# A quarter of a state-space scan's outer products on TensorE, and a quarter of its C products on GpSimd

**Trace summary.** One profiled execution on the slowest core, in us unless ns is written; L12 is line 12 of the kernel. 1 busy time (PEld: TensorE's weight loads), 2 busy tenths in 40 slices (PEclk: granted clock), 3 DMA queues, 4 the chain that ended last, 5 costly groups with the idle time before them and its releaser, 6 DMA issues.

```text
span 358.8 us, 5677 instructions
## 1 busy us (share of the span) xinstructions
PE 335.8 (94%) x2085; PEld 285.2 (79%) x2085; DVE 244.8 (68%) x399; ACT 183.1 (51%) x429; POOL 180.6 (50%) x146
## 2 busy tenths in 40 slices
PE   7899999999989999999999999999966887999996
PEld 6799999999968777677777667699965766889962
DVE  2837454856679868778785454664999999758820
ACT  4444533336366675476558746255999777030000
POOL 1364657579217763798399357790055777100000
PEclk9999999999999999999999999999989999999999
DMA  7734401200077359799947798994007000095000
GB/s 261 256 101 144 145 6 58 74 0 2 0 211 197 106 152 292 235 158 254 369 162 220 271 312 289 307 378 181 2 0 236 2 0 2 0 271 199 2 0 29
DMA packets 26253, 52.79 MB, mean 147 GB/s; under 512 B 3025, under 2 KB 18513, under 8 KB 25714
## 3 DMA queue, kind: packets, MB, share of 16 engines
q1 hardware_dynamic: 23920, 47.84, 43.2%
q10 hardware_dynamic: 2306, 4.59, 3.9%
HBM read 52.16 MB, written 0.26 MB: 146 GB/s over the span
## 4 chain that ended last, share of the span: by engine, by line
PE 74%; DVE 13%; issue 7%; DMA 2%; ACT 2%; POOL 1%; SPq 0%; DVEq 0%; ACTq 0%; POOLq 0%
PE bank L1003 16%; PE bank L1005 15%; PE bank L1004 15%; DVE dBu L931 8%; PE bank L1322 7%; PE bank L1039 4%; PE bank L1064 4%; PE bank L1303 3%; DMA w_raw<-in_wv 2%; PE bank L1028 2%; PE bank L1189 2%; PE bank L1198 1%; DVE dBu L938 1%; PE bank L1010 1%; PE bank L1105 1%
## 5 line engine op out<-in xcount | busy, mean ns | idle before, releaser
L855 DVE TENSOR_TENSOR PL<-bank,PH 128x512 fp32r<-128x512 f32 x68 | 46.4, 687 | 24.2 <-ACT bank L585 20.8
L584 ACT ACTIVATE PH<-bank 128x512 fp32r<-128x512 f32 x68 | 40.7, 599 | 42.7 <-PE bank L1005 42.6
L793 DVE TENSOR_REDUCE part_max<-bank 128x2 f32<-128x512 f32 (+1 forms) x72 | 44.0, 655 | 3.5 <-PE bank L1039 3.3
L498 POOL TENSOR_TENSOR dBu<-B_b,du 128x2048 f32<-128x2048 f32 x6 | 27.2, 4530 | 33.8 <-DVE dBu L938 33.8
L585 ACT ACTIVATE bank<-bank 128x512 f32<-128x512 f32 x68 | 40.3, 593 | 0.0
L1291 PE MATMUL bank<-dBu,ident 128*128 128x128 f32 x256 | 32.6, 287 | 8.1 <-DVE dBu L938 7.9
L1291 PEld LDWEIGHTS bank<-dBu,ident 128*128 128x128 f32 x256 | 31.0, 201 | 9.4 <-DVE dBu L938 9.0
L460 POOL TENSOR_SCALAR HH<-c_raw 128x1024 fp32r<-128x1024 f32 x7 | 19.4, 2772 | 34.6 <-PE bank L1005 21.7
L660 ACT ACTIVATE bank<-delta,a_par 128x127 f32<-128x127 f32 x112 | 33.1, 350 | 6.8 <-DVE dBu L931 6.7
L931 DVE TENSOR_TENSOR_SCAN dBu<-bank,dBu 128x1024 f32<-128x1024 f32 x14 | 31.3, 2271 | 0.0
L1003 PE MATMUL bank<-PH,VH 128*97 128x512 f32 (+1 forms) x70 | 30.0, 429 | 0.0
(11 more groups left out here) (174 smaller groups left out, 784.2 us busy)
## 6 DMA issues: line engine op xcount, KB each, us to landing
c_raw<-in_ctx SPq DMA_DIRECT2D x8, 512.0 KB, 4.5
w_gate<-in_gate_w SPq DMA_DIRECT2D x4, 896.0 KB, 6.2
w_up<-in_up_w SPq DMA_DIRECT2D x4, 896.0 KB, 10.0
w_raw<-in_wq SPq DMA_DIRECT2D x4, 768.0 KB, 4.9
WO<-in_wo SPq DMA_DIRECT2D x4, 768.0 KB, 10.5
w_dn<-in_down_w SPq DMA_DIRECT2D x3, 768.0 KB, 8.3
w_inu<-in_w_in ACTq DMA_DIRECT2D x1, 2048.0 KB, 13.9
w_out<-in_w_out SPq DMA_DIRECT2D x2, 768.0 KB, 6.2
```

The lines of the kernel that those rows point to most:

```text
L498: pool.tensor_tensor(dBu[i % 3][:], B_b[:], du[:, i:i + 1, :].to_broadcast([P, N, T]), ALU.mult).then_inc(q["dBu_pool"], 1)
L584: act.activation(PH[s % NP][:], scores[s % 3][:, :], ACT.Exp, scale=SCALE)
L793: last = dve.tensor_reduce(part_max[:, 2 * m:2 * m + 2, j], bk[:, 0:2 * w].rearrange("p (g t) -> p g t", g=2), AX_X, ALU.max)
L855: dve.tensor_tensor(PL[s % NP][:], scores[s % 3][:, :], PH[s % NP][:].bitcast(F32), ALU.subtract).then_inc(q["pl_ok"], 1)
```

**Old kernel.**

| | before |
|---|---|
| median of three runs | 361.39 us |
| profiled execution | 360.63 us |
| its span | 358.8 us |
| granted clock, mean | 0.995 |
| PE / DVE / ACT / POOL busy | 335.8 / 244.8 / 183.1 / 180.6 us |
| GpSimd's outer product, 16 states (L498) | 6 x 4530 ns |
| ScalarE's decays (L660) | 112 x 350 ns |

**Computes.**

```python
delta = softplus(dt @ Wdt.T + dt_bias)
def step(state, xs):
    d_t, B_t, C_t, u_t = xs
    dA = exp(d_t[..., None] * A)
    state = dA * state + (d_t * u_t)[..., None] * B_t[:, None, :]
    y_t = einsum('bdn,bn->bd', state, C_t)
    return (state, y_t)
...
y = ys + u * D_param
y = y * silu(gate)
return y @ W_out.T
```

**Modification.** For tiles 2 to 7, states 12 to 15 of the outer product are made by TensorE: `du` is transposed into PSUM (two tiles, then four), ScalarE copies it to `du_T`, and one product of `du_T` with four diagonal matrices of B (`b_diag`, made by GpSimd) fills bank 5. The scan of 16 states is 8 + 4 + 4 on these tiles; the last four read bank 5, and their decays lie in the second half of `dA0` in SBUF. GpSimd's outer product covers 12 states, and GpSimd multiplies states 12 to 15 of tiles 0 to 5 by C (states 8 to 15 of tile 6, as before). One load of a row of zeros and scales moves to after the scans, since its buffer is the half of `dA0`.

```diff
 SOFT = ((0, 1), (1, 4), (4, 8))
+NQ = 3 * N // 4
 DT_B_C = ((0, R), (R, R + N), (R + N, R + 2 * N))
...
         sig = at(vl_at + 20480, "sig", [P, DT, T])
+        b_diag = at(k_at + tail, "b_diag", [P, N - NQ, P])
+        du_T = at(k_at + tail + 2048, "du_T", [P, DT - 2, P])
         d_diag = at(kl_at + tail + D * 4, "d_diag", [P, DT, P])
...
             slots += [turn[i % len(turn)] for i in range(owner[:by_pool].count(h))]
-        slots += [1, 2] + list(range(4, 14)) + [1, 2]
+        slots += [1, 2] + [4, 6, 7, 5] + list(range(8, 14)) + [1, 2]
 
...
 
+        def states(i, part):
+
+            if i < 2 or part == 0:
+                return slice(part * N // 2, (part + 1) * N // 2)
+            return slice(N // 2, NQ) if part == 1 else slice(NQ, N)
+
+        def scans_before(i):
+
+            return 2 * i + max(0, i - 2)
+
         def decay(i, part):
...
             if i == 0:
-                return dA0[:, part * N // 2:(part + 1) * N // 2, :]
-            return pairs[2 * part][:, :].rearrange("p (n t) -> p n t", n=N // 2)
+                return dA0[:, states(i, part), :]
+            if part == 2:
+                return dA0[:, N // 2 + 4 * (i % 2):N // 2 + 4 * (i % 2) + 4, :]
+            n = states(i, part)
+            return pairs[2 * part][:, 0:(n.stop - n.start) * T].rearrange("p (n t) -> p n t", t=T)
+
+        def du_turned(k):
+
+            return banks[(5, 3)[k]][:, 0:(2 * k + 2) * T].rearrange("p (i t) -> p i t", t=T)
 
...
             sp_q.wait_ge(q["scan_ok"], 2)
-            for _ in range(4):
+            for _ in range(3):
                 load_unit()
...
             last.then_inc(q["diag_ok"], 1)
+            pool.wait_ge(q["spn_ok"], 2)
+            for m in range(N - NQ):
+                n = R + NQ + m
+                last = pool.tensor_scalar(b_diag[:, m, :], ident[:], sp[:, n:n + 1], None, ALU.mult)
+            last.then_inc(q["bd_ok"], 1)
+
+            def last_states(i, n):
+
+                pool.tensor_tensor(dBu[i % 3][:, n, :], dBu[i % 3][:, n, :], C_b[:, n, :],
+                                   ALU.mult).then_inc(q["yc_pool"], 1)
+
             for i in range(2, DT):
                 pool.wait_ge(q["yc_ok"], parts_before(i - 1))
+                pool.wait_ge(q["scan_ok"], scans_before(i - 1))
+                pool.wait_ge(q["bb_act"], 7)
+                last_states(i - 2, slice(NQ, N))
                 pool.wait_ge(q["du_ok"], 2 if i < 4 else 3)
...
                     pool.wait_ge(q["y_filled"], i - 2)
-                pool.tensor_tensor(dBu[i % 3][:], B_b[:], du[:, i:i + 1, :].to_broadcast([P, N, T]),
+                pool.tensor_tensor(dBu[i % 3][:, 0:NQ, :], B_b[:, 0:NQ, :], du[:, i:i + 1, :].to_broadcast([P, NQ, T]),
                                    ALU.mult).then_inc(q["dBu_pool"], 1)
 
-            pool.wait_ge(q["scan_ok"], 2 * (DT - 1))
-            half = slice(N // 2, N)
-            pool.tensor_tensor(dBu[(DT - 2) % 3][:, half, :], dBu[(DT - 2) % 3][:, half, :], C_b[:, half, :],
-                               ALU.mult).then_inc(q["yc_pool"], 1)
+            pool.wait_ge(q["scan_ok"], scans_before(DT - 1))
+            last_states(DT - 2, slice(N // 2, N))
 
...
                 if i >= 2:
-                    act.wait_ge(q["scan_ok"], 2 * (i - 1) + part + 1)
-                for m in range(part * N // 2, (part + 1) * N // 2):
-                    last = act.activation(decay(i, part)[:, m % (N // 2), 1:T], delta[:, i, 1:T], ACT.Exp,
+                    act.wait_ge(q["scan_ok"], scans_before(i - 1) + min(part, 1) + 1)
+                n = states(i, part)
+                for m in range(n.start, n.stop):
+                    last = act.activation(decay(i, part)[:, m - n.start, 1:T], delta[:, i, 1:T], ACT.Exp,
                                           scale=a_par[:, i, m:m + 1])
                 last.then_inc(q["dA_ok"], 1)
+
+            def take_turned(k):
+
+                act.wait_ge(q["dT_filled"], k + 1)
+                act.activation(du_T[:, (0, 2)[k]:(2, 6)[k], :], du_turned(k), ACT.Copy).then_inc(q["dT_ok"], 1)
 
...
                 decays(i, 0)
+                if i < 4:
+                    take_turned(i - 2)
                 decays(i, 1)
+                decays(i, 2)
                 if i == 2:
...
 
-                n = slice(part * N // 2, (part + 1) * N // 2)
-                flat = dBu[i % 3][:, n, :].rearrange("p n t -> p (n t)")
-                dve.wait_ge(q["dA_ok"], 2 * i + part + 1)
-                dve.tensor_tensor_scan(flat, decay(i, part).rearrange("p n t -> p (n t)"), flat, 0.0,
-                                       ALU.mult, ALU.add).then_inc(q["scan_ok"], 1)
+                flat = dBu[i % 3][:, states(i, part), :].rearrange("p n t -> p (n t)")
+                dve.wait_ge(q["dA_ok"], scans_before(i) + part + 1)
+                if part == 2:
+                    dve.wait_ge(q["dBu_pe"], i - 1)
+                dve.tensor_tensor_scan(flat, decay(i, part).rearrange("p n t -> p (n t)"),
+                                       flat if part < 2 else banks[5][:, :], 0.0, ALU.mult, ALU.add).then_inc(q["scan_ok"], 1)
 
...
                 n = slice(lo, hi)
-                dve.wait_ge(q["scan_ok"], 2 * i + scans)
+                dve.wait_ge(q["scan_ok"], scans_before(i) + scans)
                 dve.tensor_tensor(dBu[i % 3][:, n, :], dBu[i % 3][:, n, :], C_b[:, n, :], ALU.mult).then_inc(q["yc_ok"], 1)
...
             times_c(0, 0, N // 2, 1)
-            dve.wait_ge(q["bb_act"], 7)
-            times_c(0, N // 2, N, 2)
+            dve.wait_ge(q["bb_act"], 6)
+            times_c(0, N // 2, NQ, 2)
             dve.wait_ge(q["dBu_dve"], 4)
...
                     dve.wait_ge(q["dBu_pool"], i - 1)
-                scan(i, 0)
-                scan(i, 1)
+                for part in range(2 if i == 1 else 3):
+                    scan(i, part)
                 if i == 1:
...
                     gate_out(i - 1)
-                times_c(i, 0, N if i < DT - 2 else N // 2, 2)
+                times_c(i, 0, NQ if i < DT - 2 else N // 2, 2)
 
...
             scan(DT - 1, 1)
+            scan(DT - 1, 2)
             gate_out(DT - 2)
-            for lo in (N // 2, 3 * N // 4):
-                times_c(DT - 1, lo, lo + N // 4, 2)
+            for part in (1, 2):
+                times_c(DT - 1, states(DT - 1, part).start, states(DT - 1, part).stop, part + 1)
             gate_out(DT - 1)
...
 
+            def turn(k):
+
+                pe.wait_ge(q["du_ok"], 2 + k)
+                pe.wait_ge(*((q["gs_ok"], 2) if k else (q["scan_ok"], scans_before(2))))
+                for m in range(2 * k + 2):
+                    last = pe.transpose(du_turned(k)[:, m, :], du[:, 2 + 2 * k + m, :], ident[:])
+                last.then_inc(q["dT_filled"], 1)
+
+            def outer_quarter(i):
+
+                pe.wait_ge(q["dT_ok"], 1 if i < 4 else 2)
+                pe.wait_ge(q["scan_ok"], scans_before(i))
+                pe.matmul(banks[5][:, :], du_T[:, i - 2, :], b_diag[:, :, :].rearrange("p n t -> p (n t)"),
+                          start=True, stop=True).then_inc(q["dBu_pe"], 1)
+
             pe.wait_ge(q["diag_ok"], 1)
+            pe.wait_ge(q["bd_ok"], 1)
             for i in range(DT):
 
+                if 2 <= i < DT - 1:
+                    outer_quarter(i + 1)
                 if i < 2:
...
                 pe.matmul(banks[6 + i % 2][:, 0:T], d_diag[:, i, :], u_c[:, i, :], start=True, stop=False)
+                if 1 <= i <= 2:
+                    turn(i - 1)
+                if i == 1:
+                    outer_quarter(2)
                 pe.wait_ge(q["yc_ok"], parts_before(i) + 1)
...
                         pe.wait_ge(q["yc_ok"], 2)
-                    elif i == DT - 2 and m == N // 2:
-                        pe.wait_ge(q["yc_pool"], 1)
+                    if i < DT - 2 and m == NQ or i == DT - 2 and m == N // 2:
+                        pe.wait_ge(q["yc_pool"], i + 1)
                     elif i == DT - 1 and m >= N // 2 and m % 4 == 0:
...
```

More of the change, by code:

```diff
@@ L200, in build @@
             "ssm_filled sq_ok rms_ok spn_ok tr_filled dt_ok dt_one diag_ok delta_filled dl_a delta_ok du_ok "
-            "bb_filled bb_act bb_dve zero_ok dA_ok dBu_dve dBu_pool scan_ok yc_ok yc_pool y_filled x_new y2_ok y2_used x2_ok "
+            "bb_filled bb_act bb_dve zero_ok dA_ok dBu_dve dBu_pool dBu_pe bd_ok dT_filled dT_ok scan_ok yc_ok yc_pool y_filled x_new y2_ok y2_used x2_ok "
             "gate_filled up_filled fs_a h_part down_filled fin_ok act_seq dve_seq"
```

**Predicted.** VectorE was taken to set the time in the scans. Saving -3.2, scans +0.5, stall +1.7 and end +0.3 made -0.7 us; with 0.5 us for semaphore waits, -0.2 us: 361.2 us, range 359.4 to 362.8.

**Outcome.** New time over old: 0.9963, so close to no change.

The changed kernel takes 359.87 us (median of five runs, 359.28 to 360.71) against 361.39 us: the ratio is 0.9963, 95% interval 0.9947 to 0.9978. On another chip it took 360.04 us (12 executions) beside 361.42 us for the kernel before (25), ratio 0.9957, interval 0.9935 to 0.9980. So it is faster by 1.4 to 1.5 us, 0.4%: small, but clear of the spread.

What follows compares the result with a forecast made beforehand.

Steps and rivals of the forecast that it cites:

- VectorE's saving: VectorE, tiles 0 to 5: a quarter of the C product removed, 0.53 us less per tile, together 3.2 us.
- The third scan of a tile: VectorE, six tiles with three scans for two: estimated fixed cost 0.08 us each, 0.5 us in all.
- The stall at tile 3: VectorE waits for ScalarE's decays, behind silu table loads and transposed copies: 0.85 us twice, 1.7 us in the sum.
- The forecast's rival: Tile 3: the stall is hidden and 358.9 us results; no separate chance, faster as a whole had 0.35.
- Four states' C product: GpSimd: 1.68 us, half of 3356 ns for eight; with its outer product 5.1 us a tile, inside about 6.3 us.
- The allowance of 0.5 us for new semaphore waits: Whole change: 0.5 us allowed for added semaphore waits, taking the sum from -0.7 to -0.2 us.
- 0.3 us at the end: End of scans: GpSimd reaches its last half product about 0.6 us later, TensorE's last sums slip some 0.3 us.

**Why the prediction was right or wrong.**

The forecast was 361.2 us, between 359.4 and 362.8, with chances of 0.35 for faster and 0.40 for unchanged, so nearly even; measured were 359.87 us and, on another chip, 360.04 us beside 361.42. The time fell in the range, 1.3 us below the point: the width of the range held it, as about 1 us of the 1.5 us gained comes from an effect that the forecast did not have. For the scans it came near, -0.2 us against -0.45 in the traces, but by misses of both signs that nearly cancel. What it missed is that the kernel before usually runs slower than its trace.

In what follows, "the stretch" is the time from VectorE's outer product of tile 1 to the first feed-forward product, which holds the scans; "the sums" of a tile are TensorE's 32 matmuls that add up its 16 states; "a fall" is a time in which TensorE's granted clock goes from 1.00 to 0.50.

**The main cause of the measured gain: TensorE's clock at tile 1's sums.** In two further traces of the kernel before, both at a mean clock of 0.986, TensorE waited 2.44 and 2.03 us for the C product and then summed tile 1 in 5.47 us, partly at half the clock, where 3.84 us is usual. VectorE waited 1.0 us for the sum, and all that follows came later: the stretch was 60.50 us in both, against 59.46 in the trace at full clock there. The changed kernel's was 59.01, so the change gains 0.45 us against an execution without this fall and 1.5 us against one with it; the medians differ by 1.4 to 1.5. In 26 of 42 executions on two chips the kernel before had a mean clock of 0.986 or less; their median was 362.0 us, that of the other 16 was 360.9 us. The changed kernel, which puts transposes and an outer product ahead of tile 1's sums, was at 0.989 or above in all of its 17. Products that nobody reads in TensorE's waits ahead of the sums of tiles 1, 3, 4 and 5 of the kernel before, with nothing else changed, took the median from 361.65 to 360.36 us, with no mean clock below 0.989. In six traces with work of either kind ahead of tile 1's sums none had a fall there, in four without it three had. So the effect of the clock is shown by a run; that tile 1 carries it is read from the traces, as no run put work there alone. The forecast's step that failed is its starting point: it read every difference from one execution, the profiled one at 360.63 us and a mean clock of 0.995, and added their sum, -0.2 us, to the median of 361.39 us, which by those 42 executions stands mostly for a lower clock. It had no term for what the change does to the clock.

The Trainium skill, page "TensorE: Matmul & The Clock Gate", section "The HAM clock gate", says that the clock has two levels, chosen by how busy the engine has been of late, and that the point of the change differs from run to run. The traces agree with both: 1.00 or 0.50, and the same wait of 2.44 us ahead of tile 1's sums was followed by a fall in one execution of the kernel before and by none in another.

**VectorE's saving: nearly right.** The quarter of the C product was put at 0.53 us on each of tiles 1 to 5 and as much on tile 0, 3.2 us. The product went from 2280 to 1786 ns, 0.49 us each, and tile 0 gave 0.54 us: 5 x 0.49 + 0.54 = 3.0 us. The third scan of a tile was put at 0.08 us and cost 0.05: from the first scan's start to the gate product a late tile took 4.43 us (297.88 to 302.31) against 4.38 us (298.65 to 303.03). With the quarter taken out of the kernel before and put nowhere, that kernel took 357.92 us, so the saving is real.

**The stall at tile 3: right in place and size, wrong in what holds it.** Two stalls of 0.85 us were forecast, both by ScalarE, whose decays stand behind the silu's table loads and behind the second transposed copy. Measured were waits of 1.22 and 0.71 us in front of the first and the second scan of tile 3, 1.93 in all. The division differs because VectorE was 0.5 us earlier at tile 3 than forecast, at 276.73 us in the trace and not 277.2. But the forecast left TensorE out as a limit there. It counted the new outer product and the transposes only as a delay to the copy, though they also stand ahead of tile 2's sums, which end at 279.00 + 3.74 = 282.74 us, 0.55 us before VectorE needs them at 283.29. With the second copy moved behind tile 3's decays the stretch lost 0.5 us and no more; with the silu and its table loads left out too, nothing further, VectorE waiting 1.61 us for that sum; with 0.86 us of residual product left out on TensorE as well, another 0.83 us. So of the 1.93 us of stall only 0.5 could be had from ScalarE. The forecast's rival, the stall hidden and 358.9 us (its own terms without the stall give 361.2 - 1.7 = 359.5 us), needs both engines relieved; the run with that, silu and residual left out, took 358.24 us, and VectorE still waited 0.76 us for TensorE.

**GpSimd: too high.** Four states' C product was put at 1.68 us, half of the 3356 ns for eight. It took 1.27 us. The eight-state product starts with VectorE's own C product beside it, the four-state one does not:

```profile
302.49 1.29 DVE L980 TENSOR_TENSOR dBu<-dBu,C_b 128x1024 f32<-128x1024 f32 x1
...
302.66 3.34 POOL L521 TENSOR_TENSOR dBu<-dBu,C_b 128x1024 f32<-128x1024 f32 x1
```

Twice 1.27 is 2.54 us; the other 0.80 us would fit into the 1.12 us in which both run. The Trainium skill, page "SBUF — State Buffer", section "Who interferes with whom", says that a VectorE instruction with two SBUF inputs contends with a GpSimd instruction that reads SBUF. These rows agree; no run here separated the two instructions. The trace also has the other direction: on tiles 4 to 6 GpSimd's outer product still ran for 0.21 to 0.23 us after VectorE's C product had begun, and that took 1.85, 1.84 and 1.29 us, where it took 1.75 us on tiles 1 to 3 and 1.21 us for tile 6 in the kernel before. Otherwise GpSimd cost nothing, as VectorE never waited for it.

**The allowance of 0.5 us for new semaphore waits, and 0.3 us at the end: too high.** From the start of tile 7's scans to the feed-forward part the change lost 0.05 us (318.37 - 304.35 = 14.02 us before, 317.77 - 303.70 = 14.07 us after). GpSimd, put 0.6 us later at its last half product, began it 0.17 us after VectorE began its own part, against 0.07 before. The measured terms (VectorE's saving, six third scans, the stall and the end), -3.0 + 0.3 + 1.9 + 0.05, make -0.7 us, and the traces show -0.45. So about 0.3 us stands where 0.5 was allowed: 0.08 of it is tile 6's slower C product, and the rest was not assigned.

**What stays open.** The mean clock tells how much of the time was spent in falls, not where. With the quarter of the C product left out of the kernel before and no work added to TensorE, all six executions had 0.989 to 0.995, so shorter waits may count as well as added work; no run separated the two in the changed kernel. Six executions of the kernel before had a clock of 0.980 and a median of 364.8 us; no trace caught one. Of executions at 0.989 and above, before has a median of 360.9 us and the change of 359.95, 0.9 us apart, where the stretches of the traces are 0.45 us apart; a fall at tile 1 can hide in a mean of 0.99, as the run without the quarter of the C product had one at 0.995, but no trace of the kernel before at 0.99 was taken.

**What to carry to other kernels.**

Compare the profiled execution with the median and its mean clock with that of other executions before using it as the base of a sum: here the medians were 0.8 to 1.0 us above the trace, and two traces of such executions had one wait of 1.0 us that it lacked. Work that nobody needs, put into TensorE's waits ahead of a sum that is waited for, can be worth nearly as much as a change of the algorithm (1.3 us here, against 1.4), and cost nothing in the traced stretch, 59.46 us with and without it. And when a stall is put down to one engine, look for the one that would arrive next: here relieving ScalarE alone gave 0.5 us of 1.93, and only relieving both gave more.

**What the runs showed of the hardware that was not expected.**

In the scans a fall of TensorE's clock from 1.00 to 0.50 came after waits of TensorE of 1.91 to 2.74 us, not after each of them, and most of it lay in the sums that follow: 32 matmuls of 128 columns took 5.47 us for 3.84. At tile 1 it began in the sums (one trace has 1.00 until 272.4 us for sums begun at 271.29); at tile 0 it began in some traces in the last half microsecond of the wait. The executions of the kernel before on two chips fell into groups by their mean clock, 0.98, 0.986 and 0.989 or more, with medians of 364.8, 361.7 and 360.9 us.
